# One adaLN transformer block on eight cores: the input x in two loads of two token tiles each

## The edit

The four loads of x, one for each token tile with a semaphore each, become two loads of two token tiles with a semaphore each. A load of a pair carries 512 KB; in the destination the two tiles of a partition lie side by side, and in memory each is a row of 2 KB. The layer norm's statistics of a tile now wait for the load of its pair. No arithmetic changes.

```diff
-        d_x = [sem(f"d_x{t}") for t in range(ST)]
+        d_x = [sem(f"d_x{pair}") for pair in range(ST // 2)]
...
-            for t in range(ST):
-                sp.dma_start(res[:, t, :], x_v[t, :, :]).then_inc(d_x[t], 16)
+            for pair in range(ST // 2):
+                tiles = slice(2 * pair, 2 * pair + 2)
+                sp.dma_start(res[:, tiles, :], x_v[tiles, :, :].rearrange("t p d -> p t d")).then_inc(d_x[pair], 16)
             for k in range(KT):
                 sp.dma_start(cols_in[:, k, :, :, :], wmod_cols[k, :, :, :, :]).then_inc(d_cols[k], 16)
...
             for tiles in ((0, 1), (2, 3)):
                 for t in tiles:
-                    dve.wait_ge(d_x[t], 16)
+                    dve.wait_ge(d_x[t // 2], 16)
                     ln_stats(t)
                 ln_rstd(tiles)
```

## The program it belongs to

```python
def _layernorm(x, axis=-1, eps=1e-05):
    m = jnp.mean(x, axis=axis, keepdims=True)
    v = jnp.var(x, axis=axis, keepdims=True)
    return (x - m) / jnp.sqrt(v + eps)

mod = (_silu(L0_c) @ L0_wmod).reshape(L0_c.shape[0], 6, 1, -1)
sa, ca, ga, sb, cb, gb = (mod[:, 0], mod[:, 1], mod[:, 2], mod[:, 3], mod[:, 4], mod[:, 5])
...
h = _layernorm(x, axis=-1) * (1 + ca) + sa
x = x + ga * _L0_attn_ref(h, L0_attn_w_qkv, L0_attn_w_o)
h = _layernorm(x, axis=-1) * (1 + cb) + sb
x = x + gb * _L0_ffn_ref(h, L0_ffn_wq_gate, L0_ffn_s_gate, L0_ffn_wq_up, L0_ffn_s_up, L0_ffn_wq_down, L0_ffn_s_down)
return x
```

## Baseline

| what | value |
|---|---|
| median of 3 runs | 310.43 us (310.03 to 350.58) |
| the profiled execution's own time | 310.31 us |
| its span, slowest core | 308.5 us |
| spans of all cores | 307.8 to 308.5 us |
| mean granted TensorE clock of the cores | 0.997 to 1.000 |
| PE busy | 302.0 us (98%) |
| DVE, ACT, POOL busy | 225.3, 186.5, 128.1 us |
| DMA moved | 39.90 MB, mean 129 GB/s |

### Profiler output for the unedited kernel

The page is one execution under the profiler, slowest core; times in us unless marked ns, Lnnn a source line. Parts: engine busy times, 40 slices in busy tenths (PEclk is TensorE's granted clock), DMA queues, the critical chain, the costliest instruction groups (busy, mean ns, idle before and its releaser), DMA issues.

```text
span 308.5 us, 4208 instructions; the slowest of 8 cores (307.8 to 308.5 us)
## 1 busy us (share of the span) xinstructions
PE 302.0 (98%) x1426; PEld 252.8 (82%) x1426; DVE 225.3 (73%) x405; ACT 186.5 (60%) x357; POOL 128.1 (42%) x113
## 2 busy tenths in 40 slices
PE   7999999999999999999999999999999999999994
PEld 7887888888888888888878888888887998888883
DVE  4878889888788877969888867759787848333345
ACT  5567567867758586675586695855882446353210
POOL 1143936889554555637275545543610300000000
PEclk9999999999999999999999999999999999999998
DMA  7995972277663972775344461500520029500003
GB/s 174 312 322 148 218 221 74 72 204 173 181 176 88 291 173 77 200 221 160 92 142 112 134 150 58 136 0 0 137 69 0 3 54 286 172 1 2 0 0 140
DMA packets 12727, 39.90 MB, mean 129 GB/s; under 512 B 1824, under 2 KB 2080, under 8 KB 12192
## 3 DMA queue, kind: packets, MB, share of 16 engines
q1 hardware_dynamic: 12272, 39.21, 45.9%
q10 hardware_dynamic: 432, 0.40, 0.4%
HBM read 38.55 MB, written 1.05 MB: 128 GB/s over the span
## 4 chain that ended last, share of the span: by engine, by line
PE 70%; issue 20%; DMA 5%; SPq 2%; DVE 1%; POOL 1%; ACT 0%; POOLq 0%
PE bank L1022 68%; DMA w_int<-wmod_rows 5%; PE bank L1100 1%; POOL hT_hl L411 1%; SPq L309 1%; SPq L280 1%; SPq L307 1%; DVE bank L800 0%; PE bank L1128 0%; PE bank L1103 0%; DVE hT_hl L697 0%; ACT hF L548 0%; PE bank L1133 0%; DVE bank L797 0%; POOLq L81 0%
## 5 line engine op out<-in xcount | busy, mean ns | idle before, releaser
L1022 PE MATMUL bank<-hT_hl,w_hl 128*128 128x512 f32 x628 | 146.9, 390 | 0.0
L1022 PEld LDWEIGHTS bank<-hT_hl,w_hl 128*128 128x128 f32 x628 | 117.6, 188 | 24.8 <-issue 0.4
L379 POOL TENSOR_TENSOR w_hl<-wqkv_raw,w_hl 128x512 fp32r<-128x512 f32 x48 | 61.7, 1299 | 31.8 <-ACT w_hl L470 29.4
L1022 PE MATMUL bank<-wo_hl,v_hl 128*128 128x512 f32 x208 | 50.5, 390 | 0.0
L501 ACT ACTIVATE bank<-bank,neg_max 128x512 f32<-128x512 f32 x62 | 40.7, 656 | 11.2 <-DVE neg_max L715 11.2
L1022 PE MATMUL bank<-k_hl,q_hl 128*128 128x512 f32 x192 | 46.2, 390 | 0.5 <-DVE k_hl L771 0.5
L1022 PEld LDWEIGHTS bank<-wo_hl,v_hl 128*128 128x128 f32 x208 | 38.9, 188 | 8.1
L1022 PEld LDWEIGHTS bank<-k_hl,q_hl 128*128 128x128 f32 x192 | 36.0, 188 | 8.3 <-DVE q_hl L766 0.8
L715 DVE TENSOR_REDUCE neg_max<-bank 128x1 f32<-128x512 f32 x64 | 42.0, 688 | 0.6 <-PE bank L1022 0.5
L400 POOL TENSOR_TENSOR wo_hl<-wo_raw,wo_hl 128x512 fp32r<-128x512 f32 x16 | 20.6, 1297 | 30.2 <-ACT wo_hl L484 30.2
L405 POOL TENSOR_TENSOR v_hl<-v_sum,v_hl 128x512 fp32r<-128x512 f32 x15 | 19.4, 1295 | 25.1 <-ACT v_hl L531 25.0
(11 more groups left out here) (140 smaller groups left out, 403.0 us busy)
## 6 DMA issues: line engine op xcount, KB each, us to landing
w_int<-wffn SPq DMA_DIRECT2D x15, 768.0 KB, 6.8
wqkv_raw<-wqkv SPq DMA_DIRECT2D x15, 512.0 KB, 6.3
wqkv_raw<-wqkv SPq DMA_DIRECT2D x18, 256.0 KB, 3.7
wo_raw<-wo SPq DMA_DIRECT2D x16, 256.0 KB, 2.9
wqkv_raw<-wffn SPq DMA_DIRECT2D x3, 768.0 KB, 5.5
w_int<-wmod_cols SPq DMA_DIRECT2D x4, 512.0 KB, 8.8
hF<-wmod_rows SPq DMA_DIRECT2D x4, 512.0 KB, 7.7
res<-x SPq DMA_DIRECT2D x4, 256.0 KB, 4.3
```

The costliest lines, as they stand in the source:

```text
L379: return pool.tensor_tensor(w_hl[:, h % 2, LO, cols], wqkv_raw[:, h % 2, a, :, :].rearrange("p k n -> p (k n)"), as_f32(w_hl[:, h % 2, HI, ...
L1022: ins = pe.matmul(out_, lhsT_hl(left), rhs_hl(right), start=start and n == 0, stop=stop and n == len(passes) - 1)
```

## A guess before measuring

TensorE, busy nearly throughout, was taken as the bound, so only the start counts. A later h hidden in the wait for the gate's rows, and up to 0.3 us gained, sum to -0.3 to 0, taken as -0.1: 310.3 us (309.5 to 311.3).

## Measured

New time over old: 1.0139, so slower.

The kernel with the change takes 314.73 us (313.65 to 315.88), against 310.27 us for the kernel before in the same comparison: a ratio of 1.0139, 95% interval 1.0120 to 1.0157. It is slower by about 4.4 us.

What follows compares the result with a forecast made beforehand.

Steps and rivals of the forecast that it cites:

- The bound: Whole kernel: TensorE is busy 302.0 of 308.5 us, so only the dense matmuls' start can move, carried to the end.
- The small shifts: First 25 us: modulation columns and loads behind issued about 0.9 us earlier; layer norm and h splits 0.4 to 0.5 later.
- The failed step: Statistics of tile 0: the second tile adds some 0.85 us, less 0.45 us for earlier issue, so 0.4 to 0.5 later.
- The way to the other side: First load of x: a pair lands over 1.5 us late, h is done after 22 us, kernel ends 0.7 to 1 later.

## Afterwards

### Why the prediction was wrong

The prediction was 310.3 us, with a range to 311.3 us; the change made the kernel slower by 4.4 us, to 314.73 us. The main cause: with tiles 0 and 1 in one load, x lands late on one core of each two neighbours (cores 0 and 1, 2 and 3, and so on). There VectorE begins the statistics of the first layer norm at 6.8 to 8.4 us, where every core before began at 3.6 to 4.4 us. The layer norm stands at the head of the path on that core, and the time is that of the slowest of eight cores. With only tiles 2 and 3 paired the kernel took 310.52 us against 310.48 us; with only tiles 0 and 1 paired it took 315.08 us, all of the loss.

1. *The bound.* The prediction said that TensorE is busy nearly all the time, so that a shift of the start is carried to the end. That held: with the change VectorE's first product of the gate's modulation rows begins 6.41 us apart on cores 4 and 5 (20.31 and 26.72 us), and their spans are 6.5 us apart.

2. *The small shifts.* The prediction had the modulation columns and the gate's rows issued 0.9 us earlier, and the layer norm, with the splits of h behind it, 0.4 to 0.5 us later. The first part held: the columns were issued from about 1.75 us instead of 2.59 us. The second held only roughly, and only on the four cores that are not late. Against the same cores before, their statistics began between 0.1 us earlier and 0.8 us later (4.25 to 4.39 us against 3.57 to 4.42 us), but the last split of h did not slip: it began at 19.63 to 19.76 us, before the change at 19.84 to 20.03 us. The slip was taken up before the matmuls on the modulation columns. On core 2 the statistics began 0.62 us later and these matmuls 0.09 us later (10.00 us against 9.91 us); on core 6 they had waited for the columns before the change and no longer did. Where a core had waited for the gate's rows (0.79 us on core 2), that wait was gone too, and their first product began at 20.24 to 20.37 us instead of 20.49 to 21.32 us. That the kernel gains by this on these cores is not shown: they ended at 307.5 to 307.8 us, but single cores of the kernel before ended at 307.2 us in other executions.

3. *The failed step* is the price of waiting for the second tile. It was put at 0.85 us, from some 300 GB/s, less 0.45 us for the earlier issue, and at the same 0.4 to 0.5 us for all eight cores; a difference between cores stood in no term of the sum. The rate stood in no row; before the change core 2 moved 254 and 295 GB/s between 2 and 4 us, which is near it. Measured against the same cores before, the statistics began 2.9 to 4.3 us later on four cores (on core 5 at 8.11 us against 3.78 us). On core 5 the rate was 125 to 166 GB/s between 2 and 5 us, with gaps in the work of its DMA engines (a share of 0.60 to 0.72), against 178 to 374 GB/s before. And the load was as late as its slowest parts: its 16 semaphore increments came between 4.72 and 8.01 us, on core 4 between 3.68 and 4.23 us.

4. *The way to the other side* was named in the prediction, a load that lands over 1.5 us late, but its price of 0.7 to 1 us was too low, for two reasons. The lateness was 2.4 to 4.1 us against the undisturbed cores (6.79 to 8.38 us against about 4.3 us). And the clock was left out: on the core that ended last, TensorE stood idle for over 4 us after its warm-up transposes, and its granted clock then was 0.51 (1.2 GHz) from 12.4 to 19.2 us, so that 16 small matmuls took 3.57 us instead of 1.92 us. From the statistics to the gate's rows this core needed 18.61 us, its neighbour 15.98 us. So the 6.41 us divide into 3.78 us of late x and 2.63 us of the lower clock. On the other three late cores the same stretch took 17.24 to 17.57 us, 1.3 to 1.6 us more than 15.98 us. With 68 warm-up transposes in place of 44 the clock stayed at 1.00 in that stretch, a core with x at 6.55 us needed 15.99 us for it, and the kernel took 313.62 us. The Trainium skill, TensorE: Matmul & The Clock Gate, section "What's actually happening", describes such a gate, with half of the pulses passed when the engine has been idle; the trace agrees, with 1.00 while the warm-up ran, 0.51 after the idle time, and 1.00 again from 19.2 us.

5. *What was ruled out.* The earlier modulation columns are not the cause: held back to 2.82 us the kernel took 315.30 us. The small load of c in the same moment is not: issued behind x, 314.87 us, and with x held back until c had landed the gap was still about 2 us (6.2 to 6.4 us against 8.0 to 8.7 us). The first two microseconds of the execution are not, by the same run. Two pieces 256 KB apart are not the cause alone: laid side by side, 313.33 us. Waiting for two tiles at once is not either: before the change VectorE had begun to read the second tile by 5.1 us on every core, so both tiles had landed by then.

6. *What stays open* is why the load of a pair lands late on one of two neighbours. A contest between the two would be a guess. The late core changed from execution to execution, and between 2 and 5 us, each counted from its own start, cores 4 and 5 moved 704 and 772 KB before and 651 and 421 KB with the change. But no run shows whether two neighbours load x in the same moment at all. In the raw times of the trace with the change their first instructions lie 1.6 to 10 ms apart; whether the raw times of all cores have one zero is not shown. The Trainium skill, HBM Reference, section "Specifications (TRN2)", says that the two cores of a pair share their memory's bandwidth. By that alone, had the two run together, core 5 should have got more than it did: between 4 and 5 us core 4 moved 45 GB/s and core 5 still only 125 GB/s. No run loaded x on one core of two, so neither the sharing nor a contest is shown here. Loading the pair by halves of the columns left five cores at 5.8 to 6.9 us (313.42 us), so neither the amount of one load nor the layout in memory is the full account.

### What to carry to other kernels

Ahead of the first work of a kernel, issue what the first instruction needs in loads of its own, and join loads only behind it: joining tiles 2 and 3 cost nothing, joining tiles 0 and 1 cost all of the 4.4 us. Read the first microseconds on every core, not on the slowest alone, since the time is that of the worst core and neighbours may fare differently. A wait at the start is paid twice where TensorE has run out of warm-up work: once as time, and once at the lower clock when the work comes (3.78 and 2.63 us on the core that ended last). More warm-up work is no free cure: with 68 transposes a core whose x was there at 4.70 us ended at 309.7 us, where such cores ended at 307.5 to 307.8 us with 44.

### What the runs showed of the hardware that was not expected

A larger load was not better here. The Trainium skill, DMA: Bandwidth & Descriptors, section "Rules for kernel authors", advises to coalesce many small transfers into one large transfer, and counts those under 64 KB as mostly overhead. The loads here were of 256 KB, above that size: joining the first two took the kernel from 310.27 to 314.73 us, and the measurement decides for a first load that work waits for.

Which of two neighbours is late is not random. In the trace's DMA records, the earliest record (the loading of the program's instructions) lies 10.8 to 12.7 us ahead of the first instruction on one core of each two, and 0.1 to 11 ms ahead on the other. In the profiled execution of the change and of every kernel with pairs of tiles 0 and 1 it is the core with the short lead that has the later statistics, in all 32 pairs of neighbours of those eight kernels. Before the change the same core was the later one too, by only 0.08 to 0.65 us (for example 4.42 us on core 4 and 3.78 us on core 5). Whether the other core waits after an early loading or starts later than its neighbour is not shown, and what in this start-up makes the load late was not tried.

A load of 2 KB suffers with the large one: on the late cores of the change c was used at 6.40 to 7.99 us, on the others at 2.59 to 4.01 us. With x held back until c had landed it was used at 2.45 to 2.55 us on every core.
